# Transposed scores without mask products; forbidden exponentials set to zero by GpSimd

## What was changed

The mask of the turned scores, its product with the identity, its constant and its tile go. The turned scores start with the product of keys 0, whose output is now laid out so that the three blocks lie in the order: queries 0 with keys 0, queries 1 with keys 1, queries 1 with keys 0. `prob` holds the block first, then the head. After each exponential GpSimd writes zeros over what is forbidden: one instruction over the four triangular blocks of the pair (512 elements per partition), and for the windowed attention a second one over the two far blocks (256). The value products wait for GpSimd in place of ScalarE; the next pair's turned scores still wait for ScalarE alone.

```diff
-CONSTS = 16
+CONSTS = 15
...
-        prob = [sb(A, f"prob{n}", [P, 2, TC]) for n in range(4)]
+        prob = [sb(A, f"prob{n}", [P, 3, 2, P]) for n in range(4)]
...
+            def allow(i, s, a, p):
+                pool.wait_ge(sem("exp"), order_of(i, s, a) * PAIRS + p + 1)
+                both = prob[p % 4][:, 0:2].rearrange("p b u c -> p (b u) c")
+                ins = pool.affine_select(out=both, in_=both, pattern=[[0, 4], [1, P]], compare_op=ALU.is_ge,
+                                         fill=0.0, base=0, channel_multiplier=-1)
+                if a == 0:
+                    far = prob[p % 4][:, 2]
+                    ins = pool.affine_select(out=far, in_=far, pattern=[[0, 2], [-1, P]], compare_op=ALU.is_ge,
+                                             fill=0.0, base=-1, channel_multiplier=1)
+                ins.then_inc(sem("allowed"), 1)
...
+            allowed = {f"st{n}{a}": lambda i, s, a=a, n=n: allow(i, s, a, n) for a in range(2) for n in range(PAIRS)}
             go_through(pool, {
+                **allowed,
...
-                act.activation(prob[p % 4][:], unit[1][:, :, 0:TC], ACT.Exp).then_inc(sem("exp"), 1)
+                act.activation(prob[p % 4][:].rearrange("p b u c -> p u b c"),
+                               unit[1][:, :, 0:TC].rearrange("p u (b c) -> p u b c", b=3), ACT.Exp).then_inc(sem("exp"), 1)
...
-                pe.wait_ge(sem("exp"), order_of(i, s, a) * PAIRS + 2 * g + 2)
+                pe.wait_ge(sem("allowed"), order_of(i, s, a) * PAIRS + 2 * g + 2)
...
-                        w = prob[(2 * g + j // 2) % 4][:, j % 2]
+                        w = prob[(2 * g + j // 2) % 4][:, :, j % 2]
                         ins = pe.matmul(bank[5][32 * j:32 * j + HD + 1, c + t * P:c + 2 * P],
-                                        z.v[a][:, t, h // rep], w[:, t * 2 * P:2 * P + t * P],
+                                        z.v[a][:, t, h // rep], w[:, 1] if t else w[:, 0:3:2],
...
-                    pe.matmul(o[:, 0:TC], identb[:], mask_t[:, a], start=True, stop=False)
-                    pe.matmul(o[:, 0:2 * P], kst[a][:, key_place(n, a), 2:P + 2], qst[a][:, n],
-                              start=False, stop=False)
-                    ins = pe.matmul(o[:, 2 * P:TC], kst[a][:, key_place(n, a), P + 2:KC], qst[a][:, n, P:2 * P],
+                    pe.matmul(o.rearrange("p (b c) -> p b c", b=2)[:, :, 0:P], kst[a][:, key_place(n, a), 2:P + 2],
+                              qst[a][:, n], start=True, stop=False)
+                    ins = pe.matmul(o[:, P:2 * P], kst[a][:, key_place(n, a), P + 2:KC], qst[a][:, n, P:2 * P],
                                     start=False, stop=True)
```

More of the change, by code:

```diff
@@ L68, in constants @@
     win = [lambda q, s: (s <= q) & (q - s < 128), lambda q, s: s <= q]
-    ms, mt = [], []
+    ms = []
     for a in range(2):
@@ L74, in constants @@
         ms.append(grow(np.concatenate([c0, see(q0, s0), c1, see(q1, s0), see(q1, s1)], 1)))
-        mt.append(grow(np.concatenate([see(m, k), see(m + P, k), see(m + P, k + P)], 1)))
     mask_s = np.stack(ms, 1)
-    mask_t = np.stack(mt, 1)
     inv = (np.float32(1.0) / np.float32(10000.0) ** (np.arange(0, HD, 2, dtype=np.float32) / np.float32(HD)))
@@ L93, in constants @@
     small[:, 64:64 + MT] = np.arange(MT)
-    return {"c_shift": shifts, "c_ident": ident, "c_masks": mask_s, "c_maskt": mask_t,
+    return {"c_shift": shifts, "c_ident": ident, "c_masks": mask_s,
             "c_rope": rope, "c_prefix": prefix, "c_small": small}
 def vit_tower(nc, x, cls_tok, scharr, wqkv1, wout1, ln1, ln2, wqkv2, wo2, gate, w13, w2,
-              c_shift, c_ident, c_masks, c_maskt, c_rope, c_prefix, c_small, out):
+              c_shift, c_ident, c_masks, c_rope, c_prefix, c_small, out):
     hs = nc.dram_tensor("hs", [DUMP + 2 * P, ROW], F32, kind="Internal").ap()
@@ L138, in vit_tower @@
         mask_s = sb(A, "mask_s", [P, 2, SC], BF16)
-        mask_t = sb(A, "mask_t", [P, 2, TC], BF16)
         rope = sb(A, "rope", [P, 2, NT, 8])
@@ L473, in _ @@
                              (stage[:, 0:2 * SC], c_masks.rearrange("p a c -> p (a c)")),
-                             (prob[0][:].rearrange("p u c -> p (u c)"), c_maskt.rearrange("p a c -> p (a c)")),
-                             (prob[1][:].rearrange("p u c -> p (u c)")[:, 0:2 * P], c_prefix)):
+                             (prob[1][:].rearrange("p b u c -> p (b u c)")[:, 0:2 * P], c_prefix)):
                 sp.dma_start(dst, src).then_inc(sem("const"), 16)
@@ L701, in _ @@
             for dst, src in ((mask_s[:].rearrange("p a c -> p (a c)"), stage[:, 0:2 * SC]),
-                             (mask_t[:].rearrange("p a c -> p (a c)"), prob[0][:].rearrange("p u c -> p (u c)")),
                              (prefix[:].rearrange("p a c -> p (a c)"),
-                              prob[1][:].rearrange("p u c -> p (u c)")[:, 0:2 * P]),
+                              prob[1][:].rearrange("p b u c -> p (b u c)")[:, 0:2 * P]),
                              (identb[:], ident[:])):
@@ L888, in class_rest @@
                 after(pe, "scat")
-                pe.wait_ge(sem("masks"), 4)
+                pe.wait_ge(sem("masks"), 3)
             def conv(i, s, f):
```

## The computation

```python
# first attention: 16 heads of 16
allowed = (j <= i) & (i - j < 128)
scores = jnp.where(allowed[None, None], scores, NEG_INF)
attn = jax.nn.softmax(scores, axis=-1)
out = jnp.einsum('bhqk,bhkd->bhqd', attn, V)
...
# second attention: 16 heads, 4 key and value heads
causal = jnp.tril(jnp.ones((S, S), dtype=bool))
scores = jnp.where(causal[None, None], scores, jnp.finfo(scores.dtype).min)
probs = jax.nn.softmax(scores, axis=-1)
```

## The kernel as it stood

| what | value |
|---|---|
| median of three runs | 1699.2 us |
| profiled execution: time, span | 1701.2 us, 1699.6 us |
| TensorE products busy | 1401.3 us (82%) |
| VectorE busy | 881.2 us (52%) |
| ScalarE busy | 543.0 us (32%) |
| GpSimd busy | 399.4 us (23%) |
| mask products of the turned scores, 512 of 337 ns | 172.6 us busy |
| exponentials, 256 of 809 ns | 207.2 us busy |
| TensorE's idle time before the value products, ended by exponentials | 8.3 us |
| 600 to 800 us: TensorE, VectorE, ScalarE, GpSimd busy | 180.2, 129.7, 77.2, 39.7 us |
| granted TensorE clock, 400 to 1000 us | 1.00 |

### Profiler output for the unedited kernel

The page is one execution under the profiler, slowest core; times in us unless marked ns, Lnnn a source line. Parts: engine busy times, 40 slices in busy tenths (PEclk is TensorE's granted clock), DMA queues, the critical chain, the costliest instruction groups (busy, mean ns, idle before and its releaser), DMA issues.

```text
span 1699.6 us, 28730 instructions
## 1 busy us (share of the span) xinstructions
PE 1401.3 (82%) x9447; PEld 1056.1 (62%) x9448; DVE 881.2 (52%) x3126; ACT 543.0 (32%) x981; POOL 399.4 (23%) x552
## 2 busy tenths in 40 slices
PE   2576688898898988989988989885607999999994
PEld 0354466667567666666676676664406888888883
DVE  3333366667566666666675666663472333333331
ACT  0121233433334334334343343432242222222221
POOL 6000112121221121221212211211151333333332
PEclk9687899999999999999999999997658999999997
DMA  3222324225234333433342342321344223323224
GB/s 112 75 70 52 98 68 140 80 81 152 69 90 135 95 96 99 125 103 99 100 128 74 109 118 75 97 69 48 121 166 135 47 50 50 50 50 50 50 50 118
DMA packets 74721, 152.65 MB, mean 90 GB/s; under 512 B 14953, under 2 KB 53498, under 8 KB 70202
## 3 DMA queue, kind: packets, MB, share of 16 engines
q1 hardware_dynamic: 60314, 130.76, 26.7%
q0 software_dynamic: 14304, 20.53, 6.5%
HBM read 96.99 MB, written 56.27 MB: 90 GB/s over the span
## 4 chain that ended last, share of the span: by engine, by line
PE 57%; DVE 15%; DMA 10%; issue 5%; ACT 5%; SPq 4%; POOL 3%; POOLq 0%; DVEq 0%; ACTq 0%
PE bank L1114 6%; PE unit L1114 5%; PE bank L929 5%; PE bank L897 5%; DMA qst<-mT 4%; PE bank L979 4%; PE bank L919 3%; PE unit L1003 3%; PE unit L1129 3%; PE bank L1129 3%; PE bank L1016 3%; ACT prob L756 3%; SPq L509 3%; DVE mx L1320 3%; DMA qd<-qhl 2%
## 5 line engine op out<-in xcount | busy, mean ns | idle before, releaser
L756 ACT ACTIVATE prob<-unit 128x768 f32<-128x768 f32 x256 | 207.2, 809 | 170.8 <-PE unit L1006 163.4
L1004 PE MATMUL unit<-qst,kst 128*128 128x256 f32 x512 | 199.5, 419 | 0.0
L1003 PE MATMUL unit<-mask_t,identb 128*128 128x384 bf16 x512 | 172.6, 337 | 11.6 <-DMA qst<-mT 9.5
L1320 DVE TENSOR_REDUCE mx<-unit 128x2 f32<-128x512 f32 (+1 forms) x256 | 174.9, 683 | 4.3 <-PE unit L952 4.3
L941 PE MATMUL bank<-mask_s,identb 128*128 128x260 bf16 x256 | 73.4, 287 | 108.3 <-DVE mx L1316 68.5
L952 PE MATMUL unit<-kst,qst 128*128 128x256 f32 (+1 forms) x512 | 161.9, 375 | 0.0
L951 PE MATMUL unit<-mask_s,identb 128*128 128x256 bf16 (+1 forms) x512 | 140.3, 292 | 17.0 <-DVE mx L1320 10.4
L411 POOL TENSOR_TENSOR idle<-small 128x1 f32<-128x1 f32 x159 | 29.9, 188 | 430.4 <-DVE pos L1508 174.2
L979 PE MATMUL bank<-prob,v 128*17 128x256 f32 (+1 forms) x2048 | 111.3, 336 | 9.9 <-ACT prob L756 8.3
L897 PE MATMUL bank<-gray,band 128*128 128x512 f32 x192 | 91.3, 612 | 32.6 <-DVE gray L1285 32.6
L687 POOL DMA_INDIRECT acc<-yo,orow x72 | 112.6, 1564 | 11.8 <-issue 2.5
(11 more groups left out here) (257 smaller groups left out, 2881.3 us busy)
## 6 DMA issues: line engine op xcount, KB each, us to landing
qst<-qd SPq DMA_DIRECT2D x128, 256.0 KB
kst<-kd SPq DMA_DIRECT2D x64, 258.0 KB, 5.9
qd<-qhl SPq DMA_DIRECT2D x32, 512.0 KB, 2.8
xin<-in_x SPq DMA_DIRECT2D x32, 384.0 KB, 5.2
xt<-hs SPq DMA_DIRECT2D x72, 132.0 KB, 2.1
kd<-khl SPq DMA_DIRECT2D x16, 516.0 KB, 2.9
w13l<-in_w SPq DMA_DIRECT2D x4, 2048.0 KB, 14.1
kst<-kd SPq DMA_DIRECT2D x64, 64.5 KB, 3.1
```

The lines of the kernel that those rows point to most:

```text
L756: act.activation(prob[p % 4][:], unit[1][:, :, 0:TC], ACT.Exp).then_inc(sem("exp"), 1)
L1003: pe.matmul(o[:, 0:TC], identb[:], mask_t[:, a], start=True, stop=False)
L1004: pe.matmul(o[:, 0:2 * P], kst[a][:, key_place(n, a), 2:P + 2], qst[a][:, n], start=False, stop=False)
L1320: dve.tensor_reduce(z.mx[:, 1, heads], far[:, :, skip:KC], AX.X, ALU.max).then_inc(sem("max"), 1)
```

## Forecast, written ahead of the run

TensorE's own order, about 90% busy at full clock between 200 and 1000 us, was taken as the bound; -87 (mask products) + 75 (waits) + 16 (scatters) - 20 (VectorE) = -16 us, so 1683 us, range 1635 to 1740 us.

## Timing with the edit

New time over old: 1.083, so slower.

The kernel after takes 1841.7 us (median of four runs, 1839.1 to 1844.3), the kernel before 1699.9 us (median of four): the ratio is 1.083, with a 95% interval of 1.080 to 1.085. That is 142 us slower.

A forecast was written before the change was run, and what follows sets the result against it.

The forecast's parts named there:

- The removed mask products save 87 us, all in TensorE's order: On TensorE, two mask products fewer per pair, 0.34 us in each of 256 pairs: 87 us saved.
- Selections of 0.85 and 0.42 us: On GpSimd after each exponential: 0.85 us for 512 elements, 0.42 us for 256 more in the first attention.
- Waits of 1.0 us in the first attention and 0.55 us in the second, at three of four groups: TensorE's value products wait for selections, beyond 0.4 us of slack: 96 x 0.78 = 75 us added.
- Scatters delay selections by 1 us per image: On GpSimd, an image's four scatters, 0.99 us each, hold up selections behind them: 16 us added over 16 images.
- VectorE catches up, 20 us given back: During the value products' waits VectorE catches up; of TensorE's 54.4 us waiting for its maxima, about 20 us returns.
- The strongest way to end slower, 1736 us, was a costlier selection: Selections at the copy's cost per element, 1.14 and 0.57 us, VectorE's waits not shrinking: +37 us; chance of slower 0.37.

## Review

### Why the prediction was wrong

The prediction was a small gain, 1683 us in a range of 1635 to 1740 us; the kernel took 1841.7 us, 142 us more than before.

**The main cause is GpSimd's order of work, made worse by TensorE's clock.** GpSimd takes its list in order, and in it a selection stands behind the inverse deviations of another normalisation (one over a standard deviation), which wait for a chain of VectorE's: 0.7 us of work each, after waits of 2.51, 1.74 and 4.59 us. Before the change these delayed nothing that TensorE needed at once; now the value products wait behind them, 2.11 and 3.02 us at two places per image. With the deviations taken off GpSimd and every selection kept, the kernel took 1732.7 us, and the value products waited 36 us for selections in place of 113 us; the same replacement in the kernel before gave no time (1717.5 us against 1703.7 us), so it is not the replacement that helps. With the selections replaced by an addition of one element at the same places it took 1785.0 us, against 1699.5 us with neither selection nor mask products and no pass through GpSimd. The Trainium skill, "TensorE: Matmul & The Clock Gate", in the table at its head, calls the queue of GpSimd strictly first in, first out. The trace agrees: a selection whose exponential was done at 612.60 us began at 615.76 us, as the deviation ahead of it (0.69 us from 615.11 us) came to its end.

**TensorE's clock was left out of the sum.** In one image, after the stretches of waiting (1.09 us busy of 3.4, then 1.44 of 5.6) the granted clock was 0.50, the lower of the two levels, 1.2 GHz, for 5.6 and 5.4 us, and for 3.0 us in a third place, which stays when the deviations are away: 14.0 us in this image, 7.0 us of work lost, where the image grew by 9.7 us. With 16 idle products put into each of the two long waits the clock went from 0.883 to 0.933 and the kernel from 1841.7 to 1785.9 us. The same page of the Trainium skill, under "What's actually happening", says that the array's clock is gated by its own recent activity, to half or to all of its pulses. The rows agree: 0.50 and 1.00 are what the stretches between waits show.

Step by step:

- *The removed mask products save 87 us, all in TensorE's order.* This step failed, by 83 us. The products are gone, but the removal alone, with no selection and the value products waiting for ScalarE, gave 1699.5 against 1703.7 us: 4 us. Counted were 5.4 us per image. At full clock TensorE's busy time fell by 3.5 us (59.9 to 56.4 us), its idle time grew by 2.1 us (7.1 to 9.2 us), and the image took 65.6 against 67.0 us. Half of the images ran at a clock of 0.95 to 0.97, one of them in 68.2 us, and took back most of what the others gained. TensorE's wait for VectorE's maxima grew from 54.4 to 74.7 us between 200 and 1000 us. A TensorE 90% busy was not the bound it was taken for: part of the time set free became waiting for VectorE. With the selections in, the same removal was worth 30 us (1871.6 against 1841.7 us).
- *Selections of 0.85 and 0.42 us.* Right in kind; measured 0.638 and 0.411 us. Most of the cost was not in their duration.
- *Waits of 1.0 us in the first attention and 0.55 us in the second, at three of four groups.* The wrong way round: the first, with two selections, waited 0.34 and 0.20 us at two groups, the second 0.35, 2.11, 0.81 and 3.02 us. The 0.81 us is the plain latency of exponential, selection and handover that the prediction meant. The total came out near, 113 us of waiting against 75 and 16 us forecast, but by luck: with the deviations away the same selections made TensorE wait 36 us, so what was forecast is worth less than half of its price, and 77 us came from what was not looked at. The step considered at exponential, selection and product, and not at what else stands in GpSimd's list.
- *Scatters delay selections by 1 us per image.* They do stand ahead of two selections; the wait behind them was 0.35 us.
- *VectorE catches up, 20 us given back.* Not seen: TensorE's waits for its maxima rose from 54.4 to 62.8 us between 200 and 1000 us.
- *The strongest way to end slower, 1736 us, was a costlier selection.* It was on the right side for the wrong reason; the selection was cheaper than the forecast and the kernel 106 us slower than that.

How the 142 us divide is not a sum. From 1699.5 us, the pass through GpSimd's order adds 85.6 us and the selections themselves 56.7 us more; yet with the deviations away the same selections cost 15 us together with the removal (1732.7 against 1717.5 us). So the selections' work costs most where it stands behind a deviation; that a longer wait and a lower clock add to each other there is the likely reading, not one that a run isolates. The kernel before with its deviations replaced was itself 0.9% slower, as five of its twelve images ran at a clock of 0.98; what lowered the clock there stays open. Selections ahead of the deviations in GpSimd's list were not tried.

### What to carry to other kernels

Before work on a critical path is handed to a nearly idle engine, read that engine's list and not its busy share: what stands ahead of the new instruction, and which slow chain does it wait for? GpSimd was 23% busy, and its waiting instructions, which had cost TensorE nothing that showed, became TensorE's waits. And busy time taken off an engine is not time taken off the kernel, even at 90% busy: ask first which wait will grow in its place. Last, a wait of TensorE costs more than its length when the clock falls after it, so price it from rows at both levels.

### What was not expected of the hardware

Sixteen useless products of 256 columns at each of two places per image made the kernel 56 us faster, by keeping the granted clock at 1.00 over an image where it had been 0.89. A selection in place by position over 128x512 took 638 ns on GpSimd, less per element (1.2 ns) than the copy of 128x128 in 286 ns (2.2 ns); the sizes differ, so a fixed part of each instruction may be in that. And taking 87 us of products off an engine 90% busy left the time within 0.3%, partly as the less busy TensorE ran half of the images at a clock of 0.95 to 0.97.
